# By-key attention steps issued in pairs, in a fused embedding, attention and expert layer

## The diff under test

By-key steps go in pairs: two key scores, then the down units, then two image parts of the context, two image scores, two text parts of the context, then the other work of that pair. ScalarE takes two `exps_a` and then two `exps_b`. There are four probability buffers in place of two; the turned context keeps two buffers (one behind the probabilities, one in `sg`) in place of one for each sequence, and a copy waits for the turn that frees its buffer. Other work is laid out by pairs (`behind`), and all three quantisation steps stand in the middle stage on VectorE.

```diff
-        prob = [flat[:, i * 5 * S:(i + 1) * 5 * S] for i in range(2)]
+        prob = [flat[:, i * 5 * S:(i + 1) * 5 * S] for i in range(4)]
...
+        ctxt = [at[:, 0:QUADS * P].rearrange("p (t c) -> p t c", t=QUADS)
+                for at in (flat[:, 4 * 5 * S:], sg[:].rearrange("p i c -> p (i c)"))]
...
-        def among(s):
-            return {0: [("quant", 1)], 1: [("quant", 2)], 2: [("stat", 0), ("stat", 1)], 3: [("stat", 2), ("stat", 3)],
-                    4: [("ctx", 0)], 5: [("stat", 4)], 6: [("norm2", 0)] + [("mv", t) for t in range(T)],
-                    7: [("x2", 0), ("ctx", 1)], 8: [("norm1", 0)],
-                    9: [("norm2", 1), ("norm1", 1)], 10: [("ctx", 2)], 11: [("x2", 1)],
-                    12: [("norm2", 2), ("unit", E * T - 2), ("unit", E * T - 1), ("ctx", 3)]}.get(s, [])
+        PAIRS = NB * QUADS // 2
+        def behind(q):
+            return {1: [("stat", 0), ("stat", 1)], 2: [("stat", 2), ("stat", 3), ("stat", 4)], 3: [("ctx", 0)],
+                    4: [("mv", t) for t in range(T)] + [("norm2", 0), ("ctx", 1)],
+                    5: [("x2", 0), ("norm1", 0), ("norm2", 1), ("norm1", 1)], 6: [("x2", 1), ("ctx", 2)],
+                    7: [("norm2", 2), ("unit", E * T - 2), ("unit", E * T - 1), ("ctx", 3)]}.get(q, [])
...
-        SLOT = [1, 3, 5, 10]
+        SLOT = [0, 2, 4, 5]
...
# ScalarE
-                for s in range(NB * QUADS + 2):
-                    if s < NB * QUADS:
-                        exps_a(g, s)
-                    for what, t in among(s - 1):
+                for q in range(PAIRS + 2):
+                    if q < PAIRS:
+                        exps_a(g, 2 * q)
+                        exps_a(g, 2 * q + 1)
+                        exps_b(g, 2 * q)
+                        exps_b(g, 2 * q + 1)
+                    for what, t in behind(q):
...
# VectorE
                 if left:
-                    quantise(g + 1, 0)
+                    for i in range(3):
+                        quantise(g + 1, i)
...
-                for s in range(NB * QUADS + 1):
+                for q in range(PAIRS + 2):
                     if not first:
-                        for u in unit_after(s):
+                        for u in unit_after(q):
                             combine(g - 1, u)
-                    if s:
-                        copy_ctx(g, s - 1)
-                    for what, i in among(s):
+                    if 0 < q <= PAIRS:
+                        copy_ctx(g, 2 * q - 2)
+                        copy_ctx(g, 2 * q - 1)
+                    for what, i in behind(q):
                         event(what, i)
...
# TensorE
+                for q in range(PAIRS + 2):
+                    if q < PAIRS:
+                        txt_by_key(g, 2 * q)
+                        txt_by_key(g, 2 * q + 1)
+                    if not first:
+                        for u in unit_after(q):
+                            down(g - 1, u)
+                    if 0 < q <= PAIRS:
+                        if q == 1 and not first:
+                            comb_done.wait(pe, g - 1, FIRST + 3)
+                        context_img(g, 2 * q - 2)
+                        context_img(g, 2 * q - 1)
+                    if q < PAIRS:
+                        img_by_key(g, 2 * q)
+                        img_by_key(g, 2 * q + 1)
+                    if 0 < q <= PAIRS:
+                        context_txt(g, 2 * q - 2)
+                        context_txt(g, 2 * q - 1)
+                    for what, i in behind(q):
                         event(what, i)
```

More of the change, by code:

```diff
@@ L125, in build @@
         flat = hid[:].rearrange("p e c -> p (e c)")
-        prob = [flat[:, i * 5 * S:(i + 1) * 5 * S] for i in range(2)]
-        CT0 = EC // 2 * TOK - NB * QUADS * P
-        ctxt = flat[:, CT0:CT0 + NB * QUADS * P].rearrange("p (b t c) -> p b t c", b=NB, t=QUADS)
+        prob = [flat[:, i * 5 * S:(i + 1) * 5 * S] for i in range(4)]
         w_stage = [flat[:, i * 2 * WPIECE:(i + 1) * 2 * WPIECE].rearrange("p (k c) -> p k c", k=2) for i in range(8)]
@@ L531, in exps_a @@
                 s2_a.wait(act, g, s + 1)
-                if s >= 2:
-                    pv_done.wait(act, g, s - 1)
-                nc.scalar.activation(prob[s % 2][:, 0:3 * S], ps[:, 3 * (s % 2), 0:3 * S], ACT.Exp, scale=0.25
+                if s >= 4:
+                    pv_done.wait(act, g, s - 3)
+                nc.scalar.activation(prob[s % 4][:, 0:3 * S], ps[:, 3 * (s % 2), 0:3 * S], ACT.Exp, scale=0.25
                                      ).then_inc(exp_a.handle, 1)
@@ L539, in exps_b @@
                 s2_b.wait(act, g, s + 1)
-                nc.scalar.activation(prob[s % 2][:, 3 * S:5 * S], ps[:, 3 * (s % 2) + 1, 0:2 * S], ACT.Exp, scale=0.25
+                nc.scalar.activation(prob[s % 4][:, 3 * S:5 * S], ps[:, 3 * (s % 2) + 1, 0:2 * S], ACT.Exp, scale=0.25
                                      ).then_inc(exp_b.handle, 1)
@@ L625, in group @@
                     act.wait_ge(img_stored, 32)
-                for s in range(NB * QUADS + 2):
-                    if s < NB * QUADS:
-                        exps_a(g, s)
-                    for what, t in among(s - 1):
+                for q in range(PAIRS + 2):
[5 more added lines that the diff above has]
+                    for what, t in behind(q):
                         if what == "x2":
                             high_x(g, t, x2t_done, x2_high, x2t, x2_cols, X2_BANK[t])
-                    if s < NB * QUADS:
-                        exps_b(g, s)
                 if left:
@@ L760, in copy_ctx @@
                 pv_done.wait(dve, g, s + 1)
-                v.tensor_copy(ctxt[:, b, t], ps[:, bank, 0:TXT])
+                if t == 0 and b >= 2:
+                    ct_done.wait(dve, g, b - 1)
+                v.tensor_copy(ctxt[b % 2][:, t], ps[:, bank, 0:TXT])
                 v.tensor_copy(ctxi[:, t, IMG * b:IMG * (b + 1)], ps[:, bank, TXT:S]).then_inc(pv_copied.handle, 1)
@@ L942, in event @@
                     if left:
-                        if what == "quant":
-                            quantise(g + 1, i)
                         if what == "stat":
@@ L1111, in context_img @@
                     pv_copied.wait(pe, g, s - 1)
-                mm(ps[:, PV_BANK[s % 2], 0:S], v_img[:, s // QUADS, s % QUADS], prob[s % 2][:, 4 * S:5 * S],
+                mm(ps[:, PV_BANK[s % 2], 0:S], v_img[:, s // QUADS, s % QUADS], prob[s % 4][:, 4 * S:5 * S],
                    start=True, stop=False)
@@ L1119, in context_txt @@
                     ins = mm(ps[32 * i:32 * i + 32, PV_BANK[s % 2], 0:S], v_txt[:, b, 4 * t + i],
-                             prob[s % 2][:, S * i:S * (i + 1)], start=False, stop=True)
+                             prob[s % 4][:, S * i:S * (i + 1)], start=False, stop=True)
                 ins.then_inc(pv_done.handle, 1)
@@ L1127, in turn_ctx @@
                 for k in range(QUADS):
-                    src = ctxt[:, t, k] if t < NB else ctxi[:, k]
+                    src = ctxt[t % 2][:, k] if t < NB else ctxi[:, k]
                     ins = nc.tensor.transpose(ps[:, CTX_BANK[t], P * k:P * (k + 1)], src, ident[:])
@@ L1135, in turn_x2 @@
                 if t < 2 and not first:
-                    comb_done.wait(pe, g - 1, WITH_VALUES + len([s for s in SLOT if s < [7, 11][t]]))
+                    comb_done.wait(pe, g - 1, WITH_VALUES + len(SLOT))
                 if t >= 3 and left:
@@ L1272, in event @@
                             qk(g + 1, i)
[L1274 to L1282, removed]
-                        event(what, i)
[L1284 to L1291, removed]
+                for q in range(PAIRS + 2):
[17 more added lines that the diff above has]
+                    for what, i in behind(q):
+                        event(what, i)
                 if first:
```

## What the kernel has to compute

```python
h = concat([conv(patches) + pos, quantised_embedding(x_txt)], axis=1)     # (32, 153, 192)
scores = q @ k.T / sqrt(16) + chebyshev_bias(alphas)
h = h + (softmax(scores) @ v)                                             # on layernorm(h)
z = layernorm(h)
h = h + shared_expert(z) + sum_e combine_w[e] * expert_e(z)
# expert: (silu(z @ gate) * (z @ up)) @ down ; quantised: clip(round(w * 1024), -127, 126) / 1024
```

## Baseline

| what | value |
|---|---|
| median of 3 runs | 769.5 us (768.91 to 769.96) |
| the profiled execution | 771.31 us, its span 769.5 us |
| TensorE busy | 738.8 us (96%) |
| VectorE busy | 496.3 us (65%) |
| ScalarE busy | 314.4 us (41%) |
| chain that ended last | TensorE 84%, VectorE 9% |
| by-key stage of one group, 329.08 to 351.40 us | 22.3 us |

### Its profile

The page is one execution under the profiler, slowest core; times in us unless marked ns, Lnnn a source line. Parts: engine busy times, 40 slices in busy tenths (PEclk is TensorE's granted clock), DMA queues, the critical chain, the costliest instruction groups (busy, mean ns, idle before and its releaser), DMA issues.

```text
span 769.5 us, 17106 instructions
## 1 busy us (share of the span) xinstructions
PE 738.8 (96%) x6548; PEld 653.3 (85%) x6548; DVE 496.3 (65%) x1503; ACT 314.4 (41%) x722; POOL 129.6 (17%) x178
## 2 busy tenths in 40 slices
PE   3888999999999999999999999999999999999998
PEld 1675799879998899878998799878998699987987
DVE  6556854778376863869467773868547783748433
ACT  2416552264423563155522553145621645235320
POOL 2234220310121220310202110301203102101000
PEclk9788999999999999999999999999999999999999
DMA  7780022100400022000311004000221004000000
GB/s 232 201 290 8 2 83 72 30 22 6 154 16 15 25 64 92 23 8 26 119 37 29 24 17 141 21 10 27 82 73 26 20 9 154 1 5 27 1 1 24
DMA packets 37932, 42.68 MB, mean 55 GB/s; under 512 B 9287, under 2 KB 34967, under 8 KB 37661
## 3 DMA queue, kind: packets, MB, share of 16 engines
q1 hardware_dynamic: 35403, 37.46, 16.0%
q0 software_dynamic: 1536, 3.15, 1.5%
q10 hardware_dynamic: 912, 0.98, 0.4%
HBM read 13.25 MB, written 4.73 MB: 23 GB/s over the span
## 4 chain that ended last, share of the span: by engine, by line
PE 84%; DVE 9%; issue 2%; DMA 2%; ACT 1%; POOL 1%; ACTq 0%; SPq 0%; DVEq 0%; POOLq 0%
PE ps L997 41%; PE ps L1190 20%; PE ps L1055 4%; PE ps L1098 3%; PE ps L1112 3%; PE ps L1063 3%; PE ps L1119 2%; PE ps L1007 2%; PE ps L1014 2%; PE ps L1129 1%; DVE stats L694 1%; DVE h L776 1%; DVE ctx_n L770 1%; PE ps L1046 1%; PE ps L1015 1%
## 5 line engine op out<-in xcount | busy, mean ns | idle before, releaser
L997 PE MATMUL ps<-x2t,w_hi 128*128 128x356 f32 (+1 forms) x1152 | 280.4, 309 | 0.0
L997 PE MATMUL ps<-x2t,w_lo 128*128 128x256 f32 (+1 forms) x768 | 223.8, 303 | 0.0
L997 PEld LDWEIGHTS ps<-x2t,w_hi 128*128 128x128 f32 x1152 | 197.3, 188 | 0.2
L1190 PE MATMUL ps<-w_down,hid 128*128 128x192 f32 (+1 forms) x960 | 183.4, 334 | 1.9 <-DVE h L840 1.9
L829 DVE TENSOR_TENSOR hid<-sg,ps 128x256 f32<-128x256 f32 (+1 forms) x192 | 90.9, 473 | 131.5 <-PE ps L997 110.0
L1190 PEld LDWEIGHTS ps<-w_down,hid 128*128 128x128 f32 (+1 forms) x960 | 154.1, 187 | 6.6 <-DVE h L840 2.2
L997 PEld LDWEIGHTS ps<-x2t,w_lo 128*128 128x128 f32 x768 | 144.2, 188 | 0.0
L565 ACT ACTIVATE sg<-ps 128x256 f32<-128x256 f32 (+1 forms) x192 | 81.5, 424 | 123.6 <-PE ps L997 118.6
L743 DVE TENSOR_REDUCE mx<-ps 128x4 f32<-128x612 f32 x96 | 73.8, 785 | 8.8 <-PE ps L1055 8.7
L845 DVE SCALAR_TENSOR_TENSOR h<-ps,rt,h 128x192 f32<-128x192 f32 (+1 forms) x120 | 49.9, 416 | 34.5 <-PE ps L1190 32.4
L534 ACT ACTIVATE hid<-ps 128x459 f32<-128x459 f32 x96 | 53.2, 554 | 31.1 <-PE ps L1098 21.6
(11 more groups left out here) (130 smaller groups left out, 979.5 us busy)
## 6 DMA issues: line engine op xcount, KB each, us to landing
q_stack<-qk_parts SPq DMA_DIRECT2D x48, 160.0 KB, 2.7
k_stack<-qk_parts SPq DMA_DIRECT2D x45, 160.0 KB, 2.8
q_stack<-qk_parts SPq DMA_DIRECT2D x48, 80.0 KB, 2.1
hid<-in_w_split SPq DMA_DIRECT2D x8, 458.0 KB, 6.1
k_stack<-qk_parts SPq DMA_DIRECT2D x42, 80.0 KB, 2.0
out<-h SPq DMA_DIRECT2D x8, 384.0 KB
hid<-in_patches SPq DMA_DIRECT2D x4, 300.0 KB, 9.6
w_down<-in_w_down SPq DMA_DIRECT2D x1, 1152.0 KB, 8.7
```

What stands on the lines that cost most here:

```text
L997: ins = mm(out, l, r, start=(i == 0), stop=(i == 4))
L1190: ins = mm(ps[0:n_tok(t), bank, 0:D], hid[:, CH * e + c, tok_cols(t)], w_down[:, CH * e + c], start=(c == 0), stop=(c == CH - 1))
```

## A guess before measuring

TensorE was taken to bound the by-key stage, about 22.3 us in each of eight groups. Roughly 2 us gross a group, less waits of 0.8 and 0.3, was put at 0.7 to 0.8 net, some 5.5 in all: 764.0 us, range 757 to 772.

## Timing with the edit

Slower: a run takes 1.5% more time than it did.

The change makes the kernel slower: 781.98 us (median of 4 runs, 781.34 to 782.71) against 769.48 us (median of 4 too). The ratio is 1.0151, 95% interval 1.0133 to 1.0169. The forecast was 764.0 us.

What follows compares the result with a forecast made beforehand.

Steps and rivals of the forecast that it cites:

- A step pays a round trip, and a pair pays it once: By-key stage: operation switches and the wait for ScalarE's exponential come once per two steps, about 1.97 us against 2.48.
- four terms: One pair on TensorE: two key scores 0.55 us, two context starts 0.61, image scores 0.16, rest of the context 0.65.
- The pairs gain 2 us a group gross: By-key stage: roughly 2 us a group; pairs with an expert unit gain less, the first pair nothing.
- a wait of 0.8 us for VectorE at the end of the stage: Between the first and second x2 turn: TensorE waits 0.8 us behind ScalarE's copy, the split and two norms.
- The sum: Per group: roughly 2 us gross, less 0.8 and 0.3 us, written as net 0.7 to 0.8 us.
- 0.3 us more at the start of the gate matmuls: Start of the gate matmuls: 0.3 us more wait, as context adding and the first hidden product come later.
- Most of the change shows in the seven groups with units: Of some 5.5 us gained in all, most was to come in the seven groups with units.
- The way to a slower time: By-key stage: VectorE's lumps delay context copies, pairs wait for banks, 1 us a group lost net: 777 us; slower 0.24.

## Looking back

### Why the prediction was wrong

The forecast said faster, 764 us; the kernel became slower, 769.5 to 782.0 us (ratio 1.0151, 1.0133 to 1.0169).

**The main cause** is the layout of the other work, not the pairing. The change puts context turns, norms and x2 turns about one pair later in the by-key stage than the steps before had them. VectorE is idle for a third of the first half of the stage, before as after (4.02 of 12.04 us, 4.13 of 11.92). From the last pairs on it has no time to spare, and it carries its backlog into the gate stage, where TensorE waits for it. With that late layout alone, on single steps, the kernel took 787.3 us against 770.3; with the pairs and the early layout it took 768.6. The part from the first gate matmul to the last turn of the second normed input (x2) was 13.46 us before, 15.52 after, 15.53 with the late layout on single steps, and 14.02 with the pairs and the early layout.

Point by point:

- *A step pays a round trip, and a pair pays it once: 1.97 us for a pair against 2.48.* Right where no expert unit stands in the pair: the trace has 1.97 us. Its four terms measured 0.54, 0.66, 0.14 and 0.63 us, where 0.55, 0.61, 0.16 and 0.65 were estimated, so the mechanism holds, and that the sum agrees to the hundredth is luck. Only one pair of a group is of this kind.
- *The pairs gain 2 us a group gross, 1.2 us after a wait of 0.8 us for VectorE at the end of the stage.* Too much. The wait was seen rightly: TensorE stood 0.74 us for the second x2 turn. But the stage became only 0.54 us shorter (22.32 to 21.78), and 0.83 us with the layout held late in both (22.61 to 21.78). With the wait added back that is an estimated 1.3 us gross in place of 2. The sum was not clean either: 2 less 0.8 and 0.3 is 0.9 us net a group, and 0.7 to 0.8 was written.
- *0.3 us more at the start of the gate matmuls.* This is the step that failed. The part behind the first gate matmul became 2.06 us longer in the group shown, more than even the gross gain that was forecast. The forecast looked only at the first wait behind the stage. But VectorE stood in one chain: each late context addition delayed the norm behind it, the hidden product behind that and the x1 split behind that. There was also a hole of 0.93 us in the chain, where a norm waited for GpSimd right behind the context turn whose statistics it needs; with that one turn moved a pair earlier the kernel took 773.9 us, and a group 0.96 us less.
- *Most of the change shows in the seven groups with units.* The split that counts is another one: the seven groups that have a successor to normalise lost 1.6 us each (88.40 to 90.00 us), and the last, which has none, lost 0.2 us from its maxima to its last gate and up matmul (64.96 to 65.16).
- *The way to a slower time: VectorE's lumps hold back the context copies, and pairs wait for their banks, 777 us.* The engine was the right one, the place was not. The trace after has one wait of a context matmul for a copy, 0.8 us in the whole run; before there were eight, 2.3 us in all. The waits are at the turns and in the gate stage.

That VectorE's work, and where it stands, sets the time shows directly: one extra VectorE operation of 1.34 us a group behind the first pair left the changed kernel at 781.2 us; behind the fifth pair it made 790.0 us. Moving the three quantisation steps alone changed nothing that can be measured (769.7 us, ratio 0.9989, 0.9970 to 1.0007).

VectorE's busy share, 65% before and 64% after, hides all of this. The Trainium skill, "Perfetto Trace Analysis", section "Optimization Strategy", says that the most-contended engine can change over time where a kernel has several regimes, and to look for gaps within the regime of interest. This trace agrees in part: in the first part of the gate stage VectorE was busy 13.14 of 15.52 us (85%). TensorE was still the busier, 14.02 us, so it is the waits named above, and not the shares, that show which engine set the time. The Trainium skill, "Perfetto Trace Analysis", section "Identifying the Most-Contended Engine", warns that the matmul busy share is not a good measure of how close TensorE is to its limit ("roofline"). The trace agrees: in the by-key stage before, TensorE was busy for 22.09 of 22.32 us, and a pair still took 0.51 us out of two steps.

What stays open: with the pairs and the early layout the part behind the first gate matmul still took 14.02 us against 13.46. The one wait over 0.2 us in it is 0.60 us of a turn of x1 for VectorE's split of an earlier one. Whether a finer layout would give that back is not shown.

### What to carry to other kernels

When work in an engine's queue is regrouped, sum the queue of every other engine from the point where it stops being idle, through the next stage, to where it is idle again, and not just to the first wait. In the changed kernel VectorE, at 64% of the span, was busy for 15.58 of the 18.39 us from 346.89 to 365.28, and an operation added in that stretch was paid almost whole (1.1 of 1.34 us a group). Put work that feeds a later stage about as early as its inputs allow (a context turn right behind the copies that it needs still cost 0.25 us), and leave something between a statistic and the operation that needs its round trip through another engine.

### What the runs showed of the hardware

Two exponentials that have nothing to wait for overlap in ScalarE: a pair of 128x306 takes 0.74 us where one takes 0.43 (two would be 0.86). Four context matmuls into two banks take 0.66 us to the next operation (342.25 to 342.91), and two took 0.45 before (335.46 to 335.91). By these numbers an estimated 0.24 us, about half of the single step's figure, does not grow with the number of matmuls. Right behind a down unit two took only 0.35 us before (334.32 to 334.67) and four 0.62 after (340.32 to 340.94), which leaves an estimated 0.08 us, so most of that fixed part goes with what stands ahead of the matmul.

After the same 1.92 us of idle time near the end of the kernel, TensorE ran the closing 108 matmuls in 17.8 us in six of the eight profiled executions (mean granted clock 0.98 to 1.00, where 1.00 is 2.4 GHz). In the other two, the kernel before and the one with a single context turn moved, the same matmuls took 19.50 us at a mean of 0.93, with at least 3 us at 0.50 (1.2 GHz) in the kernel before. The change and the moved turn touch nothing in that part, so a difference of 1.7 us between two single executions need not come from an edit.
